# A top-2 mixture of experts inside a fused chain: tokens sorted by expert on the chip, in plain fp32, in place of all experts on all tokens in split precision

### What is the reference?

```python
# L0: each sequence picks one of 8 experts (128 -> 512 -> 128, exact gelu), residual, layer norm
h = gelu(einsum('bsh,bhi->bsi', x, Wi[id0]) + bi[id0]); r = h @ Wo[id0] + bo[id0] + x
x1 = layernorm(r) * gamma[id0] + beta[id0]
# L1: layer norm, a norm over the 32 tokens of a sequence, style (gamma, beta), then top-2 of 8 experts
h = layernorm(x1) * ln_g + ln_b
h = (h - mean_t(h)) * rsqrt(var_t(h) + 1e-8) * gamma[:, None] + beta[:, None]
probs = softmax(h @ router_w)
gates, idx = top_k(probs, 2);  gates = gates / gates.sum(-1)
combine = zeros((N, 8)).at[arange(N)[:, None], idx].add(gates)
hid  = relu(einsum('nd,edf->nef', h, exp_w1) + exp_b1)      # 8 experts, 128 -> 512
eout = einsum('nef,efd->ned', hid, exp_w2) + exp_b2         # 512 -> 128
x2 = x1 + einsum('ned,ne->nd', eout, combine)
# L2: a 128 -> 32 -> 32 -> 128 adapter by domain id, residual, layer norm
# L3: one of three small MLPs by condition, residual, layer norm
```

### What was edited?

The first layer's 8 groups all run ahead of the experts. Then each half of 512 tokens has 1024 pairs (token, expert). On the chip, VectorE computes from the top-2 choice the rank of each pair within its expert (`rank`, `ranks`: triangular and all-ones matmuls count) and lays the pairs into 15 tiles of 128 slots: tile t < 8 is the first 128 of expert t, and 7 overflow tiles take what goes beyond, with their expert found at run time (`over_tables`). A one-hot matrix by slots (`slots_of`, on VectorE, 128x512 a piece) and fp32r matmuls (`dispatch`, high and low part of the tokens) gather the tokens of 4 tiles at a time. Each tile runs 4 plain fp32 matmuls up and 4 down, 128x128x128; ScalarE makes two of the four relu pieces and VectorE the other two, and VectorE adds the output bias. The tiles' outputs are stored to DRAM, and GpSimd gathers each token's two rows back with indirect DMAs; VectorE multiplies by the gates and adds to `x1` (`add_experts`), which is then transposed for L2. The loads of `wi` copies are shared out over three engines, the splits of weights and hidden layer are gone, and the layouts of SBUF and PSUM change. L2 and L3 of the second half are issued after L3 of the first unit.

```diff
+NOV = 2 * T // P - 1
+NT = E1 + NOV            # 15 tiles a half
+CH = 4                   # tiles gathered at a time
+NTI = NH * NT            # 30 tiles
+RWI, RWO, ROV, RHID = 3, 4, 3, 3
...
+            def dispatch(c, k):
+                w = P * tiles_in(k)
+                for i in range(GH):
+                    pe.wait_ge(oh_slots, oh_count(c, k, i))
+                    pe.matmul(X_BANK[:, 0:w], hr_hi[:, c, t], oh[:, k, i, 0:w], start=i == 0, stop=False)
+                    mm = pe.matmul(X_BANK[:, 0:w], hr_lo[:, c, t], oh[:, k, i, 0:w], start=False, stop=i == GH - 1)
...
             def l1_up(n):
+                for f in range(NF):
+                    if n and f == 0:
+                        pe.wait_ge(relu_act, FA * n)
+                    if n and f == FA:
+                        pe.wait_ge(relu_dve, (NF - FA) * n)
+                    mm = pe.matmul(up_place(f), w_up(n, f), x_slot[:, k % 2, a:a + P], start=True, stop=True)
-                    pe.matmul(bank_u(u), whi, hi, start=True, stop=False)
-                    pe.matmul(bank_u(u), whi, lo, start=False, stop=False)
-                    pe.matmul(bank_u(u), wlo, hi, start=False, stop=True).then_inc(up1_done, 1)
...
             def l1_down(n):
+                    mm = pe.matmul(y_place(n), hid[:, n % RHID, f, :], w_down(n, f), start=f == 0, stop=f == NF - 1)
...
+            for g in range(NG):                       # TensorE: all 8 groups, then the experts
+                ...
+            route(0); h2_turn(0); rank(0); dispatch(0, 0); l1_up(0)
+            for n in range(NTI):
+                if t % CH == CH - 2 and chunk_of(t) + 1 < NCH:
+                    dispatch(c, chunk_of(t) + 1)
+                if n + 1 < NTI:
+                    l1_up(n + 1)
+                l1_down(n)
+                side(n)
+            z3_turn(0); l3_a(0, 0..3); l3_b(0); l3_out(0, 0..3)
+            for u in (1, 2):
+                x2_turn(u); l2_down(u); l2_expert(u); l2_residual(u); l2_up(u)
...
+                for g in range(NG):                   # VectorE
+                    l0_sum(g)
+                    if g in (3, 5):
+                        time_norm_a((g - 3) // 2)
+                    if g in (4, 6):
+                        time_norm_c((g - 4) // 2)
+                    if g + RWI < NG:
+                        pick_wi(g + RWI)
+                    if g == NG - 1:
+                        top2(0)
+                    l0_norm(g)
+                    if g in (3, 5):
+                        time_norm_b((g - 3) // 2)
+                    if g == NG - 1:
+                        ranks(0)
+                    l1_ln(g)
+            h2_rows(0)
+            for i in range(GH):
+                slots_of(0, 0, i)
+            for n in range(NTI):
+                side(n)                               # slots_of of later chunks, tables, norms, top2(1), ...
+                relu(n)
+                if n >= 1:
+                    y_out(n - 1)
+            l2_sum(0); l2_norm(0); ...; l3_sum(0); add_experts(4); add_experts(5); l3_norm(0)
+            l2_block(1); l2_sum(1); add_experts(6); add_experts(7); l2_norm(1); ...
...
+            def gather_y(g):                          # GpSimd
+                for k in range(2):
+                    G.indirect_dma_start(y_tok[:, i, k, :], None, y_rows[c],
+                                         bass.IndirectOffsetOnAxis(ap=pos[:, c, k, i:i + 1], axis=0))
...
+            for g in range(GH):
+                gather_y(g)
+            rs_l2(0)
+            gather_y(GH); gather_y(GH + 1)
+            rs_l3(0)
+            gather_y(GH + 2); gather_y(GH + 3)
+            rs_l2(1)
```

More of the change, by code:

```diff
@@ L91, in build_program, with wi_sel, wo_sel @@
         rows3 = sb("rows3", [96, NROW], BF16)
[L95 to L110, removed]
-            pass
-        w_raw_ring = sb("w_raw", [P, RAW, 2 * FF])
-        wi_sel0 = sb("wi_sel0", [P, GRP, FF])
-        wo_sel0 = sb("wo_sel0", [P, GRP, FF])
+        wi_all = sb("wi_all", [P, E0, FF])
+        wi_ring = sb("wi_ring", [P, RWI, GRP, FF])
+        with nc.sbuf_tensor("wo_ring", [P, RWO, GRP, FF], F32) as wo_ring:
+            pass
+        oh = sb("oh", [P, NCH, GH, CH * P], F32R)
+        w_res = sb("w_res", [P, E1, WC])
+        w_ov = sb("w_ov", [P, ROV, WC])
+        def wi_sel(g):
+            return wi_ring[:, g % RWI]
+        def wo_sel(g):
+            return wo_ring[:, g % RWO]
         oh0 = sb("oh0", [96, NTOK], BF16)
@@ L178, in build_program @@
         tscale = sb("tscale", [P, 2, PS])
[L179 to L182, removed]
+        hr_hi = sb("hr_hi", [P, NH, T], F32R)
+        hr_lo = sb("hr_lo", [P, NH, T], F32R)
+        iota_w = sb("iota_w", [P, P], I32)
+        iota_f = sb("iota_f", [P, 8, P])
+        pcol_i = sb("pcol_i", [P, 1], I32)
+        pcol = sb("pcol", [P, 1])
+        idx_i = sb("idx_i", [P, E1], I32)
+        idx = sb("idx", [P, E1])
+        tri = sb("tri", [P, P], BF16)
+        ones = sb("ones", [P, P], BF16)
+        below = sb("below", [P, E1, E1])
+        steps = sb("steps", [P, 4])
+        page = sb("page", [P, 2, E1])
         logit = sb("logit", [P, GH, E1])
@@ L188, in build_program @@
         ratio = sb("ratio", [P, GH])
[L189 to L198, removed]
+        gate = sb("gate", [P, NH, 3, GH])
+        eqk = sb("eqk", [P, 2, GH, E1])
+        sel = sb("sel", [P, GH, E1], BF16)
+        sel_f = sb("sel_f", [P, GH, E1])
+        rk = sb("rk", [P, GH, E1])
+        over = sb("over", [P, E1, 4])
+        nov = sb("nov", [P, E1])
+        pre8 = sb("pre8", [P, E1, E1])
+        ovp = sb("ovp", [P, E1])
+        ove = sb("ove", [P, E1])
+        t_from = sb("t_from", [P, NOV, E1])
+        t_to = sb("t_to", [P, NOV, E1])
+        t_in = sb("t_in", [P, NOV, E1])
+        ov_f = sb("ov_f", [P, NOV])
+        ov_i = sb("ov_i", [P, NH, NOV], I32)
+        rk2 = sb("rk2", [P, GH, E1])
+        rk_t = sb("rk_t", [P, GH, NOV, E1])
+        rk_o = sb("rk_o", [P, GH, NOV])
+        d_page = sb("d_page", [P, E1])
+        pos_a = sb("pos_a", [P, GH, E1])
+        pos_k = sb("pos_k", [P, 2, GH, E1])
+        pos_f = sb("pos_f", [P, 2, GH])
+        pos = sb("pos", [P, NH, 2, GH], I32)
+        x_slot = sb("x_slot", [P, 2, CH * P])
+        y_slot = sb("y_slot", [P, NCH * CH, D])
+        y_tok = sb("y_tok", [P, GH, 2, D])
         l2g = sb("l2g", [P, NG, A2 + 2])
@@ new lines, in store_y @@
+                def store_y(c, k):
+                    n = tiles_in(k)
+                    sp.wait_ge(y_ev, NT * c + CH * k + n)
+                    sp.dma_start(y_rows[c][P * CH * k:P * (CH * k + n), :].rearrange("(t p) d -> p t d", p=P),
+                                 y_slot[:, CH * k:CH * k + n, :]).then_inc(st_y[c][k], 16)
+                for g in range(GH):
+                    fetch_wo(g)
+                sp.dma_start(x_t[:, T:2 * T], in_x_t[:, T:2 * T]).then_inc(ld_xt[1], 16)
+                for g in range(GH, NG):
+                    fetch_wo(g)
@@ new lines, in _ @@
+                for e in range(E1):
+                    fetch_res(e)
+                sp.dma_start(mats[:, MAT_EARLY:NMAT], in_mats[:, MAT_EARLY:NMAT]).then_inc(ld_mats_l3, 16)
+                sp.dma_start(bcast[:], in_bcast).then_inc(ld_bcast, 16)
+                for c in range(NH):
+                    o = NOV * c
+                    fetch_ov(o)
+                    fetch_ov(o + 1)
+                    fetch_ov(o + 2)
+                    store_y(c, 0)
+                    store_y(c, 1)
+                    fetch_ov(o + 3)
+                    fetch_ov(o + 4)
+                    fetch_ov(o + 5)
+                    store_y(c, 2)
+                    fetch_ov(o + 6)
+                    store_y(c, 3)
@@ L529, in style @@
                 pe.matmul(S1[:, 0:B], w[:, D:2 * D], st1[:], start=True, stop=True).then_inc(sty_mm, 1)
-            def keep_warm(n):
-                for _ in range(n):
-                    pe.matmul(IDLE_BANK, oh0[:, 0:P], oh0[:, 0:T], start=True, stop=True)
             def l0_up(g):
@@ new lines, in rank @@
+            def rank(c):
+                pe.wait_ge(sel_ready, c + 1)
+                if c == 0:
+                    pe.wait_ge(tri_ready, 1)
+                picked = sel[:, :, :].rearrange("p g e -> p (g e)")
+                w = GH * E1
+                pe.matmul(RANKS, tri[:], picked, start=True, stop=False, skip_group_check=True)
+                for k in range(1, GH):
+                    pe.matmul(RANKS[:, E1 * k:w], ones[:], picked[:, 0:w - E1 * k], start=False, stop=k == GH - 1,
+                              skip_group_check=True)
+                for i in range(GH):
+                    mm = pe.matmul(COUNTS, ones[:], sel[:, i, :], start=False, stop=i == GH - 1, skip_group_check=True)
+                mm.then_inc(rank_mm, 1)
@@ new lines, in l1_down, with x2_turn @@
+            def l1_down(n):
+                if n >= 2:
+                    pe.wait_ge(y_ev, n - 1)
+                for f in range(NF):
+                    if f < FA:
```

(255 more changed lines are left out.)

954 lines of the change are left out of this document (398 added, 556 removed).

### Where does the old version spend its time?

The page is one execution under the profiler, slowest core; times in us unless marked ns, Lnnn a source line. Parts: engine busy times, 40 slices in busy tenths (PEclk is TensorE's granted clock), DMA queues, the critical chain, the costliest instruction groups (busy, mean ns, idle before and its releaser), DMA issues.

```text
span 205.0 us, 3335 instructions
## 1 busy us (share of the span) xinstructions
PE 171.9 (84%) x1048; PEld 123.1 (60%) x1048; DVE 158.9 (78%) x351; ACT 99.8 (49%) x179; POOL 114.3 (56%) x122
## 2 busy tenths in 40 slices
PE   0649987899999897896766989999999998889970
PEld 0403654555667685674546766878887774568960
DVE  3375187696978789999999699999879995454583
ACT  2274514447398396672733247356466672304420
POOL 2672165657546877594397276674667776212331
PEclk9999997579999999799995799999999999999998
DMA  6999989999946460120110000311001110000011
GB/s 173 391 324 366 337 267 337 313 373 351 393 110 241 158 190 2 51 51 0 54 50 1 0 0 8 99 53 54 26 26 54 51 51 0 0 3 0 0 53 51
DMA packets 12987, 25.95 MB, mean 127 GB/s; under 512 B 2202, under 2 KB 2970, under 8 KB 12842
## 3 DMA queue, kind: packets, MB, share of 16 engines
q1 hardware_dynamic: 12394, 25.24, 36.2%
q10 hardware_dynamic: 288, 0.36, 0.6%
q0 software_dynamic: 288, 0.14, 0.3%
HBM read 25.13 MB, written 0.56 MB: 125 GB/s over the span
## 4 chain that ended last, share of the span: by engine, by line
PE 42%; DVE 36%; POOL 8%; issue 6%; DMA 4%; ACT 1%; SPq 1%; POOLq 0%; ACTq 0%; DVEq 0%
PE ps L670 5%; PE ps L672 5%; PE ps L671 5%; DVE hid_lo L1247 3%; POOL rs L1429 3%; PE ps L558 3%; DVE hid_hi L1245 3%; PE ps L653 3%; DMA rows<-rows_q 3%; PE ps L655 3%; PE ps L654 3%; DVE gated L1255 3%; DVE hn L1196 2%; DVE hn L1197 2%; DVE w_lo_late L1168 2%
## 5 line engine op out<-in xcount | busy, mean ns | idle before, releaser
L959 ACT ACTIVATE r<-ps,cols 128x512 f32<-128x512 f32 x64 | 41.8, 692 | 36.6 <-PE ps L655 31.6
L1460 POOL TENSOR_TENSOR hid_lo<-r,hid_hi 128x512 fp32r<-128x512 f32 x32 | 45.8, 1446 | 5.1 <-ACT hid_hi L964 4.9
L1469 POOL TENSOR_TENSOR acc<-acc,gated 128x512 f32<-128x512 f32 x15 | 20.5, 1365 | 28.5 <-DVE gated L1255 28.5
L1247 DVE TENSOR_TENSOR hid_lo<-r,hid_hi 128x512 fp32r<-128x512 f32 x32 | 31.9, 996 | 1.1
L1245 DVE CAST hid_hi<-r 128x512 fp32r<-128x512 f32 x32 | 25.0, 780 | 0.1
L1428 POOL TENSOR_SCALAR rs<-mv 128x1 f32<-128x1 f32 (+2 forms) x22 | 6.4, 289 | 30.1 <-DVE mv L1284 11.4
L964 ACT ACTIVATE hid_hi<-ps,cols 128x512 fp32r<-128x512 f32 x32 | 22.2, 695 | 0.0
L1429 POOL TENSOR_TENSOR rs<-rs,half_exp 128x1 f32<-128x1 f32 (+2 forms) x22 | 15.7, 714 | 1.8
L670 PE MATMUL ps<-hid_hi,w_hi_late 128*128 128x512 f32 x32 | 14.0, 438 | 2.7 <-DVE gated L1255 2.4
L653 PE MATMUL ps<-h_hi,w_hi_late 128*128 128x512 f32 x32 | 12.9, 402 | 1.8 <-issue 1.8
L670 PE MATMUL ps<-hid_hi,w_hi_early 128*128 128x512 f32 x32 | 13.6, 426 | 0.0
(11 more groups left out here) (196 smaller groups left out, 386.4 us busy)
## 6 DMA issues: line engine op xcount, KB each, us to landing
wo_sel<-in_wo_dram SPq DMA_DIRECT2D x32, 256.0 KB, 4.4
wi_sel<-in_wi_dram SPq DMA_DIRECT2D x16, 256.0 KB, 5.0
w_raw<-in_w_dram SPq DMA_DIRECT2D x8, 512.0 KB, 6.5
gb<-gate_rows SPq DMA_DIRECT2D x16, 256.0 KB, 3.2
wi_all<-in_wi_dram SPq DMA_DIRECT2D x1, 2048.0 KB, 8.3
wo_sel<-in_mats_dram SPq DMA_DIRECT2D x1, 576.0 KB, 5.3
x_t<-in_x_t_dram SPq DMA_DIRECT2D x2, 256.0 KB, 6.8
mats<-in_mats_dram ACTq DMA_DIRECT2D x1, 320.0 KB, 2.8
```

The costliest lines, as they stand in the source:

```text
L959: nc.scalar.activation(r1[:, u % NR, :], bank_u(u), ACT.Relu, bias=col(c)).then_inc(relu_done, 1)
L1247: V.tensor_tensor(hid_lo[n % 2][:, f, :], r1[:, u % NR, :], hid_hi[n % 2][:, f, :].bitcast(F32), ALU.subtract).then_inc(lo_dve, 1)
L1460: G.tensor_tensor(hid_lo[n % 2][:, f, :], r1[:, u % NR, :], hid_hi[n % 2][:, f, :].bitcast(F32), ALU.subtract).then_inc(lo_pool, 1)
```

### How long did it take before?

| | before |
|---|---|
| median of 3 runs | 209.99 us (208.57 to 211.32) |
| the profiled execution's own time | 206.81 us |
| its span in the trace | 205.0 us |
| mean granted TensorE clock | 0.947 of full |
| PE busy | 171.9 us (84%), 1048 instructions |
| DVE busy | 158.9 us (78%), 351 instructions |
| ACT busy | 99.8 us (49%), 179 instructions |
| POOL busy | 114.3 us (56%), 122 instructions |
| chain that ended last, by engine | PE 42%, DVE 36%, POOL 8%, issue 6%, DMA 4% |

### Did it help?

New time over old: 1.2165, so slower.

| | before | after |
|---|---|---|
| median | 209.28 us (207.17 to 211.32, 4 runs) | 253.36 us (252.5 to 255.7, 4 runs) |
| ratio to before, with 95% interval | | 1.2165 (1.2019 to 1.2311) |
| span of the profiled execution | 205.0 us | 253.9 us |
| mean granted TensorE clock | 0.947 | 0.833 |
| PE, DVE, ACT, POOL busy | 171.9, 158.9, 99.8, 114.3 us | 168.5, 119.2, 66.0, 62.9 us |

The account below looks back on a forecast made before the run. VectorE, bounding the old expert stage together with TensorE, was taken to bound the new one at 80 us of work, 95 with stalls. First tile at 71 us + stage 95 + tail 48 = 214 us, range 199 to 230.

Parts of the forecast that it names:

- 71 us to the first tile: Front: eight groups at about 4.9 us each, then top-2, one-hot pieces and dispatch; first tile near 71 us, was about 45.
- 95 for the expert stage: Expert stage: 80 us of VectorE work, with long side pieces ahead of the relu stalling TensorE; 95 us taken.
- 48 for the tail: After the last tile: first unit's L3, second half's gated adds and half the gathers follow; about 48 us, was 29.
- Slower than before: Whole kernel: slower by over 2%, chance 0.50; within 2% 0.28; faster by over 2% 0.22.
- The step that failed: First layer: each group passes VectorE, GpSimd, VectorE, GpSimd, VectorE in order, about 4.9 us a group.
- the start: Front: the first group's product was taken to end at 22.7 us, as in the kernel before.
- The prices: Expert stage: fp32 matmul 0.22 us, relu pieces and output at most 0.4 us each, one-hot piece about 0.68 us.
- VectorE's 80 us of work and 15 us of stalls: Expert stage: VectorE work 80 us, stage taken as 95 us because side pieces ahead of the relu stall TensorE.
- all else: VectorE in the expert stage: ranks, tables, positions, norms, gates and gated adds, estimated at 30 us.
- the 73 forecast: TensorE in the expert stage: tiles 53 us, dispatch about 13, side work about 7, together 73 us; old stage about 130.

### Why was the prediction wrong?

**What was forecast and what came.** The forecast was 214 us, made of 71 us to the first tile, 95 for the expert stage and 48 for the tail. It took 253.4 us. The profiled execution shows 106.2, 95.4 and 52.4 us. Slower than before was forecast, with a chance of one half, and came; the loss was 44 us instead of about 5.

**The main cause of the slowdown is the front, the stretch up to the first expert matmul: it grew from 44.9 to 106.2 us, 61.3 us.** The shorter expert stage (130.4 to 95.4 us) gave back 35.0, and the longer tail, from the last expert product to the end (29.7 to 52.4 us), took 22.7. Within the front the largest cause that a run isolates is the place of the copies of `wi`: GpSimd copied its part for the group three further on only after both layer norms of the present one, and VectorE after that group's statistics. With nothing but these copies moved ahead of the group's statistics and norms, the kernel took 226.8 us, 1.098 times the kernel before instead of 1.217, and the first tile started at 78.7 us, 27.5 us earlier. Executions with an unchanged front differ by 2 us there.

**The step that failed: the time from one group of the first layer to the next, put at about 4.9 us for the way through VectorE, GpSimd, VectorE, GpSimd and VectorE.** The term counted the norms' round trip and left the copies and TensorE out of the ring. Measured from the end of one group's output product to the end of the next, this pitch was 8.5 us over seven groups, and 10.0 to 11.5 us for the five that waited for a copy. A copy that has to wait for the norms joins that round trip to TensorE's: norms, copy, product with `wi`, then, behind it in TensorE's order, the transposes and the output product of the next group, and its norms again. The waits showed it: TensorE stood idle 23.7 us for GpSimd's copies, which themselves take 0.6 us each. The norms' round trip itself was sized well: with the copies moved ahead, VectorE's queue ran from one group's statistics to the next one's in 4.5 us, and the pitch was 4.6 us. In the kernel before there was no such wait: VectorE made the copies of the first four groups ahead of all norms, and the later groups' `wi` came by DMA. The order of each engine's queue stands in the code of the change; following one group from queue to queue would have found the ring. A smaller wait of the same kind stayed even then: ScalarE's two copies for group 6 stood behind its part of the norm over the 32 tokens, and TensorE was idle 3.1 us before that group's product. No run moved them.

**A second term of the front was missing: the start.** The first group's output product was put at 22.7 us, where it had ended before; it ended at 32.2. The small loads went out beside a 2 MB load, which before the change stood behind two of them in SyncE's queue, and the first landed after 8.6 us instead of 2.8. The Trainium skill says under "DMA: Bandwidth & Descriptors", section "Issuing engines are not separate DMA queues", that transfers started by different engines run on the same 16 DMA engines and interleave; the trace agrees: the small load, issued by ScalarE, took 8.6 us beside the large one, issued by SyncE. With the large load held back until the small ones had landed, the first transfer took 2.7 us and the first group's product with `wi` started at 17.7 instead of 22.8 us (13.5 before the change): 5.1 of the 9.3 us. The other 4.2 us are not separated by a run; the second small transfer took 8.8 us, and 10.3 with the large load held back, instead of 6.4. The first tile then started 4.8 to 6.9 us earlier, but only 3.3 us earlier where the copies had been moved too.

The two terms account for the miss of the front, 35.2 us: 9.5 us of start and 25.5 us of pitch (59.8 us for seven groups, not 34.3). The way from the last group's product to the first tile was left 14 us by the forecast and took 14.2.

**The clock made it worse, and did not cause it.** From 32 to 92 us the granted clock averaged 0.69, and a group's product with `wi` took 1.94 us where it takes about 1.0 at the upper level of 2.4 GHz: TensorE had stood idle 4 to 6.5 us before each. The Trainium skill describes under "TensorE: Matmul & The Clock Gate", section "HAM oscillation — how this bites in real kernels", a kernel whose short bursts of matmuls, with waits for DMA between them, fall back to the lower clock each time. The trace agrees, with waits for a copy in place of DMA: 1.94 us a product behind each of these waits. Ten idle matmuls ahead of five of the products raised the clock to 0.87 and brought the first tile 5 to 7 us earlier, while the order of the copies stayed; moving the copies brought 27.5 us and the clock to 0.95 by itself.

**The expert stage: the total right, partly by luck.** 95 us were forecast and 95.4 measured. The prices held: a plain fp32 matmul 0.22 us when back to back, a relu piece on VectorE 0.35 us, an output 0.28 us, a one-hot piece of 128x512 0.68 us. But the 95 us were VectorE's 80 us of work and 15 us of stalls, and VectorE was busy 61 us of 96: relu pieces and outputs took 27, one-hot pieces 16 and all else 18, where 30 had been put down for that. TensorE was busy 81 us instead of the 73 forecast, at a granted clock of 0.94, and idle for 15, of which 6 us waiting for VectorE's relu pieces and 4 for ScalarE's copies of the gathered tokens. So TensorE's work and its waits make the stage, and two errors in opposite directions met at the right number.

**The tail: 4.4 us more than forecast, and its cause is settled only in part.** 48 us were forecast, 52.4 measured. The trace shows the transposes ahead of the second half's L2 starting 20.3 us after the last tile, where the first matmul of the second half's L2 came 1 us after the last expert product before the change; 19 of the 23 us lie there. Neither of two reasons named for it stood alone. With the last gathers issued 13 us earlier the tail was 51.9 us. With the L2 of groups 4 and 5, the second unit, moved ahead of the output products of the first unit's L3 it was 50.4 us, as the third unit then waited for the first one's norms in VectorE's queue, and with the copies and the large load moved as well it was 52.1. A tail with all three units interleaved on every queue was not tried. Nor is it shown what of the remaining factor 1.084, with all three changes of order, is due to sending eight groups ahead of the experts instead of four: the front is still 75.4 us there against 44.9, the tail 52.1 against 29.7, and the stage saves 34. By the pitch of 4.6 us, four more groups would be about 18 of the 30.5 us that are left of the front, an estimate.

### What carries over to other kernels?

When work is moved to the front of a pipeline, its ring is counted through all queues: take the last instruction of group g that a later group needs, on every engine, and look at what stands ahead of it in that engine's order. A refill that needs only a free buffer belongs ahead of the work that waits for other engines, or a 0.6 us copy costs 4 to 6.5 us a round, as here. Small loads that the start needs go out before a large one, whichever engine issues them. And less matmul work pays only in its own stage: what was hidden beside that stage comes out at both ends.

### What did the runs show of the hardware that was not expected?

The power on GpSimd grows with the columns, not only by a start cost: 0.60 us for 128x1, 1.09 for 128x4 and 1.81 for 128x8 elements, while the multiply-add on the same tiles ahead of it took about 0.2 us for 128x1. An indirect gather of 128 rows of 512 bytes held GpSimd for 1.00 us, with 0.30 us between two, so the eight gathers of a half cost it about 10 us.

A transfer of three small tables (18 KB each) took 6.4 us before the change, 8.8 after it, and 10.3 us where the 2 MB load was issued just ahead of it, 4.8 us into the run, with others behind that. Holding a large load back for one small transfer moved part of the crowding to the next one.
